# Where GpSimd waits for the fill that follows each row gather

**Profile.** One profiled execution on the slowest core, in us unless ns is written; L12 is line 12 of the kernel. 1 busy time (PEld: TensorE's weight loads), 2 busy tenths in 40 slices (PEclk: granted clock), 3 DMA queues, 4 the chain that ended last, 5 costly groups with the idle time before them and its releaser, 6 DMA issues.

```text
span 13128.7 us, 99111 instructions
## 1 busy us (share of the span) xinstructions
PE 4874.6 (37%) x25608; PEld 2499.9 (19%) x25608; DVE 6248.9 (48%) x22280; ACT 2405.8 (18%) x3237; POOL 9880.9 (75%) x16484
## 2 busy tenths in 40 slices
PE   6788247714820477014820477014810000110000
PEld 3344114212310142013310242012410000100000
DVE  5556774586673345076683345086683000181000
ACT  3244013411400134011400134011400000000000
POOL 0000578888788788888788788888888888888887
PEclk8789568856955688556955688556855555555555
DMA  2102031211200312011200312011200000000000
GB/s 41 32 11 25 10 43 25 34 20 26 34 15 14 46 25 34 14 19 26 34 14 14 46 26 33 14 19 32 27 14 14 17 12 12 16 17 14 12 12 14
DMA packets 439187, 296.88 MB, mean 23 GB/s; under 512 B 190700, under 2 KB 400045, under 8 KB 438381
## 3 DMA queue, kind: packets, MB, share of 16 engines
q1 hardware_dynamic: 175032, 154.61, 7.1%
q0 software_dynamic: 262144, 134.74, 7.0%
q10 hardware_dynamic: 1440, 1.18, 0.0%
HBM read 204.96 MB, written 6.72 MB: 16 GB/s over the span
## 4 chain that ended last, share of the span: by engine, by line
POOL 74%; issue 12%; PE 7%; DMA 4%; DVE 3%; ACT 1%; SPq 0%; ACTq 0%; POOLq 0%; DVEq 0%
POOL got L179 59%; POOL nudge L187 7%; POOL got L213 4%; POOL got L207 4%; DMA got<-in_L_ffn_expert_v,expert 3%; PE ps L1393 1%; PE ps L1376 1%; PE ps L1341 1%; DVE a_part L1495 1%; POOL merged L221 0%; PE ps L590 0%; PE ps L477 0%; PE ps L602 0%; ACT a_ex L1442 0%; PE ps L753 0%
## 5 line engine op out<-in xcount | busy, mean ns | idle before, releaser
L179 POOL DMA_INDIRECT got<-in_L_ffn_expert_v,expert x8192 | 7903.1, 965 | 3185.4 <-issue 1549.7
L1763 PE MATMUL ps<-ident,merged 128*128 128x128 f32 x128 | 37.7, 411 | 4999.4 <-POOL merged L221 3883.3
L1790 DVE BATCH_NORM_STATS2 p_stats<-p_proj 128x6 f32<-128x256 f32 x64 | 22.1, 412 | 3925.5 <-ACT p_proj L1781 3925.5
L1495 DVE TENSOR_REDUCE a_part<-ps 128x1 f32<-128x512 f32 (+3 forms) x2304 | 1365.5, 640 | 318.5 <-PE ps L1341 312.8
L1442 ACT ACTIVATE a_ex<-ps 128x1024 f32<-128x1024 f32 (+2 forms) x1408 | 1318.0, 964 | 902.9 <-PE ps L1376 633.6
L1341 PE MATMUL ps<-a_ka,a_qa 96*128 96x512 bf16 (+11 forms) x3584 | 1000.0, 363 | 276.6 <-DMA a_ka<-a_parts 183.7
L1763 PEld LDWEIGHTS ps<-ident,merged 128*128 128x128 f32 x128 | 21.2, 201 | 5019.4 <-POOL merged L221 3470.8
L187 POOL MEMSET nudge<- 128x1 f32 x7612 | 906.2, 119 | 3.4
L1376 PE MATMUL ps<-a_qa,a_ka 99*128 99x512 bf16 (+12 forms) x3584 | 855.6, 330 | 51.7 <-DMA a_qa<-a_mt 39.3
L1774 ACT ACTIVATE p_mT<-ps 128x256 f32<-128x256 f32 x64 | 24.5, 383 | 3995.3 <-PE ps L1763 3994.5
L1393 PE MATMUL ps<-a_ex,a_va 128*32 128x512 f32 (+3 forms) x5632 | 719.7, 583 | 60.0 <-ACT a_ex L1442 59.5
(11 more groups left out here) (319 smaller groups left out, 10184.1 us busy)
## 6 DMA issues: line engine op xcount, KB each, us to landing
got<-in_L_ffn_expert_v,expert POOLq DMA_INDIRECT x8192
a_qa<-a_parts SPq DMA_DIRECT2D x288, 128.0 KB
a_ka<-a_parts SPq DMA_DIRECT2D x288, 128.0 KB
e_w<-in_L_ffn_W SPq DMA_DIRECT2D x64, 128.0 KB
e_w<-in_L_ffn_W SPq DMA_DIRECT2D x8, 1024.0 KB
p_wi<-in_L_ffn_W_inT SPq DMA_DIRECT2D x12, 256.0 KB
p_wo<-in_L_ffn_W_outT SPq DMA_DIRECT2D x12, 256.0 KB
x<-in_L_attn_x SPq DMA_DIRECT2D x2, 1024.0 KB
```

What stands on the lines that cost most here:

```text
L179: pool.indirect_dma_start(self.got[slot][:, j, :], None, self.a["L3_ffn_expert_v"], bass.IndirectOffsetOnAxis(self.expert[:, i, col:col + ...
L1495: dve.tensor_reduce(dst, bank, AX.X, ALU.max).then_inc(s["freed"], 1)
```

**Timings so far.**

| what | value |
|---|---|
| median of 3 runs | 13129.39 us (13125.7 to 13130.45) |
| the profiled execution's own time | 13130.57 us |
| its span in the trace | 13128.7 us |
| GpSimd (POOL) busy | 9880.9 us, 75% of the span |
| VectorE (DVE) busy | 6248.9 us, 48% |
| TensorE (PE) busy | 4874.6 us, 37% |
| first and last gather begin | 1441.9 and 13090.7 us |
| the chain of work that ended last | GpSimd 74%, issue 12%, TensorE 7%, DMA 4%, VectorE 3% |
| in that chain: the gathers, L179 | 59% |
| in that chain: the fills, L187 | 7% |
| gathers' waits for rows to land | 194.4 us, 56 times |
| wait of the first gather for its indices | 1432.1 us, once |

**Reference program.**

```python
def _L3_ffn_ref(x, W_in, keys_a, keys_b, u_shared, expert_v, W_out, ln_w, ln_b):
    D, H, K, S = (256, 8, 16, 128)
    HD = D // H
    ...
    top_expert_idx = jnp.take_along_axis(prod_i_flat, top_pos, axis=-1)
    top_weights = jax.nn.softmax(top_scores, axis=-1)
    sel_v = expert_v[top_expert_idx]
    ...
    weighted_v = jnp.einsum('bthk,bthkd->bthd', top_weights, sel_v)
    expert_out = activation * weighted_v
    merged = expert_out.reshape(B, T, Dm)
    proj = merged @ W_out.T
    ...
```

**Patch.** The wait for the fill's signal stood in front of the next fill, which is behind the next gather. It now stands directly behind the fill, which is in front of the next gather, and it counts the fill just issued.

```diff
@@ -182,10 +182,9 @@
             if behind and j in STEPS:
                 self.weigh(pool, n - 1, STEPS.index(j))
             else:
-                if self.nudges:
-                    pool.wait_ge(s["nudged"], self.nudges)
                 pool.memset(self.nudge[:, :], 0.0).then_inc(s["nudged"], 1)
                 self.nudges += 1
+                pool.wait_ge(s["nudged"], self.nudges)
```

**Estimate beforehand.** The prediction took GpSimd's own instruction stream, first gather to last, as the bound. It added 7,612 fills x 0.07 us = 533 us to 13,129 us, giving 13,662 us, and predicted 13,660 us, range 13,125 to 13,930 us.

**Outcome.** Run time went up by 5.3%.

The changed kernel takes 13823.6 us (median of 8 runs, 13812.64 to 13834.42), the kernel before 13128.8 us in the same series: a ratio of 1.0529 with a 95% interval of 1.0518 to 1.0541. The change costs 694.8 us. It is slower, as forecast, and by more than the 533 us of the forecast's sum. The profiled execution took 13825.0 us, with a span of 13823.1 us. The first gather begins at 1441.6 us and the last at 13787.2 us: the stretch between them is 697 us longer than before, so the whole cost lies in it.

A forecast was written before the change was run, and what follows sets the result against it.

The forecast's parts named there:

- the 533 us of the forecast's sum: In front of gathers behind a fill: 7,612 fills at about 0.07 us each, added to 13,129 us.
- GpSimd's own instructions bound this stretch: From first to last gather, GpSimd's own instruction stream sets the time: 8,192 gathers of 0.965 us, 7,612 followed by a fill.
- The wait taken away in front of the fill had cost nothing: In front of each fill: the removed wait was satisfied long before, so the fill starts where the gather ends; no gain.
- A gather already begins only once the instruction before it has ended, plus a start of its own: In front of gathers before the change: idle 0.19 us behind a fill, 0.16 us behind a group's final addition.
- The signal comes ahead of the gather's own 0.19 us, and the two add up: Between fill and next gather: serial case, held likelier, adding about 0.07 us per fill, 533 us in all.
- The rival, that the signal comes inside the 0.19 us: Between fill and next gather: the signal travels within the existing idle time, nothing added, 13,130 us; chance of within 0.2%: 0.20.
- About 0.07 us for each: Added wait per fill, in front of the next gather, read from sums beginning 0.07 us after the product they await.
- A fill's signal that takes 0.11 us would give 13,960 us: In front of gathers behind a fill: a slower case, the fill's signal taking 0.11 us, for a time of 13,960 us.

**Why the kernel became slower, and what the prediction missed.**

The main cause: each gather behind a fill now waits for that fill's signal, so its start is counted from the fill's end. In the kernel before it began 0.305 us after the end of the gather in front of it, however long the fill between them took; now it begins 0.271 us after the fill's end, which for the usual fill is 0.385 us after that gather. GpSimd sets the pace from the first gather to the last, so 0.080 us for each of 7,533 fills, 603 us, goes straight into the time. With the wait left at its place but asking for the fill before the last one, the kernel took 13135.8 us, 1.0005 times the time before: that the awaited signal is the newest one is the whole cost. The place of the wait and the 4,031 extra records that came with it cost nothing that can be measured.

- GpSimd's own instructions bound this stretch: right. The stretch from the first gather to the last grew by 697 us and the whole by 694.8. The gathers' own time stayed (7903.1 and 7904.7 us), the wait for rows grew by 10 us, and the idle time in front of gathers grew by 688.6 us.
- The wait taken away in front of the fill had cost nothing: right. Fills follow the gather without a gap in both kernels.
- A gather already begins only once the instruction before it has ended, plus a start of its own: right behind a step of the weighted sum (0.16 us after its end), wrong behind a fill. In the kernel before 16 gathers began before the fill in front of them had ended, one of them 0.31 us after the start of a fill of 1.20 us. The two rows that the forecast read, with a fill of 0.12 us, could not show this.
- The signal comes ahead of the gather's own 0.19 us, and the two add up: right in that a held gather begins later, and this was the step with the real choice in it. The rival, that the signal comes inside the 0.19 us and the time stays at 13,130 us, fell: the gap is 0.27 us. Holding only half of the gathers gave gaps of 0.27 and 0.19 us in turn, and cost 337 us for one half and 370 us for the other. But the two parts are not as told: the trace has the signal 0.010 us after the fill's end, and the 0.19 us was no time of its own behind the fill's end.
- About 0.07 us for each: a little low, and near by luck. It was read from a product whose sum follows 0.07 us behind it; there 0.07 us is the whole time from one instruction's end to the start of the one held for it. The same time from a fill to a held gather is 0.27 us. What the change adds is the 0.385 us from the end of one gather to the start of the next less the 0.305 us of before, 0.080 us, which makes 603 us and not 533.
- A fill's signal that takes 0.11 us would give 13,960 us: by its own sum that is 13,966 us, and it lies outside the range given, which ends at 13,930 us.
- Missed: the pause. In front of one gather in 110, GpSimd stands still for longer. In the kernel before, 0.58 us of gap showed there, against 0.19 elsewhere; with the gather held it is 1.79 us, which adds 73 us over 67 such gathers. When three gathers in 110 were not held, among them the one with the pause, the gap was 0.58 us again and the kernel took 13737.35 us. That GpSimd runs ahead of a gather that isn't held, and so hides part of the pause, fits this but is not shown. The sum of 603 and 73 us, with some 15 us by which the kernel before had been spared the length of its long fills, is 691 of the 695 us.

The forecast therefore had the direction and the path right, and that a held gather can't make its start early; what that start is counted from it had wrong. Its only term, 533 us, was mis-sized: 70 us more by 0.080 us in place of 0.07 us, 73 us more by a pause that the rows chosen did not show, and 15 us by the long fills.

The page "Perfetto Trace Analysis" of the Trainium skill, section "GPSIMD Engine Instruction", puts the moment at which a signal is visible to the engines behind the end that the profiler reports, and gives no time for that step. Here a signal is recorded 0.010 us after the fill's end and the gather held for it starts 0.26 us later; when in between it became visible no run shows. The same section of the Trainium skill advises to time GpSimd by the spacing of starts. By that measure the median step from one gather to the next with a fill between them went from 1.249 to 1.327 us: 0.078 us, close to the 0.080 us of the gaps. On the pause, the page "Advanced Engine Details and Errata" of the Trainium skill, section "Sequencer Loop", has instructions pushed into a queue, where they wait for their semaphores, and others read and queued while microcode runs; no run here shows that queue itself, only that holding a gather lengthens the gap.

**What to carry to other kernels.**

A wait for an engine's own last instruction can cost although that instruction is short: here the next gather had not waited for the fill's end, and now does. If the order that the wait protects is not needed at once, put it behind a longer instruction, as the kernel before does, or alternate two buffers and wait for the older one. Count how often a wait of this kind is passed: 0.08 us is nothing once, and 4.6% of this kernel's time at 7,533 times. To see what a start is counted from, look for the few instructions in front of it that took unusually long: a usual gap of 0.19 us reads the same whether or not the end is waited for. And look for the longest gaps of a line beside its mean, since a wait can lengthen those by more than the rest (here from 0.58 to 1.79 us).

**What the runs showed of the hardware that was not expected.**

- A gather that waits for nothing recent begins 0.303 to 0.315 us after the end of the gather in front of it, with a fill of 0.11 to 0.64 us between them, and so up to 0.33 us before the fill's recorded end (3,449 gathers; among the gathers that also wait for rows one began 0.89 us before it). Behind a step of the weighted sum it begins 0.16 us (median) after that step's end. Why a fill that takes long does not hold the gather was not tried.
- A pause of GpSimd that comes with every 110th of these gathers (128 rows of 32 numbers each), at the same gathers in all six traces, whatever the number of instructions between them. Its gap is 0.58 us at the median where neither the gather nor its neighbours are held and 1.79 us where the gather is. Behind a step of the weighted sum it mostly does not show (0.16 us at the median, as at other gathers). What the pause is was not tried.
- A second wait in front of a gather, which becomes an instruction of its own on GpSimd, cost nothing measurable when its signal was there: 4,031 more records, ratio 1.0005 (0.9995 to 1.0014).
- Holding the neighbours of the pausing gather, not the gather itself, lengthened its gap too (85.2 us over 67 gaps, against 45.5 before). Why it is only in part was not settled.
